# Two attention layers with top-k and expert stages on one core: the last sum on other engines, key halves and scores reordered, norms by a negated mean

### What does this kernel compute?

```python
x = x + L0_xattn(layernorm(x), ctx)   # 16 heads; softmax over the 32 largest scores of 361
x = x + L0_ffn(layernorm(x))          # 8 experts, 2 per token, and a shared one
x = x + L1_xattn(layernorm(x), ctx)   # 16 heads with rotary keys and queries; softmax over all 361
x = x + L1_ffn(layernorm(x))          # weights and tokens rounded to a 6-bit grid, then x @ W.T + bias
```

### What was edited?

Who does the last sum, where two pieces of TensorE work stand, and how a norm is written.

The last sum X4 = (feed-forward result in PSUM bank PB) + X3 was VectorE's in half tick 54. On all steps but the last, ScalarE now copies the bank to X4 in tick 26, and POOL adds X3 in tick 27; VectorE waits for the earlier sum before it writes X3 again. The first half of the second attention's keys (`k1a`) goes from the head of tick 0 to its end, and ScalarE reads it in tick 1. In tick 26 the second attention's scores go ahead of the weighted sums and the transposes. The norms on POOL make a negated mean by one more small operation, and then add and multiply where they subtracted and multiplied.

```diff
+        minus_mean = sb("minus_mean", [TOK, 4])
+        SOONER = (26, 28)
 # TensorE
+            def first_keys(st, mid):
+                if st.off == 1:
+                    pe.wait_ge(late_loaded, 16 * N_LATE)
+                pe.wait_ge(ctx1_loaded, mid.n(16, 16))
+                keys(A, PA, st, "k1a", "wk1", 0, ctxT1).then_inc(A.full, 1)
             def work(st, k):
                 if mid:
-                    if k == 0:
-                        if st.off == 1:
-                            pe.wait_ge(late_loaded, 16 * N_LATE)
-                        pe.wait_ge(ctx1_loaded, mid.n(16, 16))
-                        keys(A, PA, st, "k1a", "wk1", 0, ctxT1).then_inc(A.full, 1)
                     if k == 1:
                         keys(B, PB, st, "k1b", "wk1", 1, ctxT1).then_inc(B.full, 1)
...
-                    if b1 and alone(b1):
+                    if b1 and (alone(b1) or k in SOONER):
                         scores1(st, b1, s1_of(st, k)[0])
                     if k % 2 == 0:
                         weighted1(st, k)
...
-                    if b1 and not alone(b1):
+                    if b1 and not alone(b1) and k not in SOONER:
                         scores1(st, b1, s1_of(st, k)[0])
+                    if mid and k == 0:
+                        first_keys(st, mid)
 # ScalarE
-                    if k == 0:
+                    if k == 1:
                         wait(act, k1_ready, mid.n(KC))
                         read(A, st, "k1a", [(KP[:, 0, :], PA[:, 0:KEYS], None)])
-                    if k == 1:
                         read(B, st, "k1b", [(KP[:, 1, :], PB[:, 0:KEYS], None)])
...
+                if tail and k == 26 and st.off != LAST_STEP:
+                    act.wait_ge(stored, tail.n(16, 16))
+                    read(B, st, "ff", [(X4[tail.par][:, :], PB[0:TOK, 0:DM], None)])
 # VectorE
                     if h == 17 + d:
                         B.wait_full(dve, st, "out1")
+                        wait(dve, x4_ready, tail.n(1))
                         nc.vector.tensor_tensor(X3[:, :], PB[0:TOK, 0:DM], X2[tail.par][:, :], ALU.add).then_inc(B.free, 1)
...
-                    if h == 54:
+                    if h == 54 and st.off == LAST_STEP:
                         B.wait_full(dve, st, "ff")
-                        dve.wait_ge(x3b_ready, tail.n(1, 1))
+                        dve.wait_ge(x3b_ready, 1)
                         dve.wait_ge(stored, tail.n(16, 16))
                         nc.vector.tensor_tensor(X4[tail.par][:, :], PB[0:TOK, 0:DM], X3[:, :], ALU.add).then_inc(B.free, 1)
-                    if h == 55:
+                    if h == 55 and st.off == LAST_STEP:
                         B.wait_read(dve, st, "ff")
                         dve.sem_inc(x4_ready, 1)
 # POOL
                 m = link(nc.gpsimd.tensor_scalar(rstd[:, n:n + 1], mv[:, n, 1:2], 1e-5, None, ALU.add))
+                link(nc.gpsimd.tensor_scalar(minus_mean[:, n:n + 1], mv[:, n, 0:1], -1.0, 1.0, ALU.mult, ALU.mult))
                 linked(m)
...
-                nc.gpsimd.tensor_scalar(XN[n][:, :], x, mv[:, n, 0:1], rstd[:, n:n + 1], ALU.subtract, ALU.mult).then_inc(xn_ready[n], 1)
+                nc.gpsimd.tensor_scalar(XN[n][:, :], x, minus_mean[:, n:n + 1], rstd[:, n:n + 1], ALU.add, ALU.mult).then_inc(xn_ready[n], 1)
...
-                            nc.gpsimd.tensor_tensor(X3[:, :], X3[:, :], bff[:, :], ALU.add).then_inc(x3b_ready, 1)
+                            marks["b"] = link(nc.gpsimd.tensor_tensor(X3[:, :], X3[:, :], bff[:, :], ALU.add))
+                            if st.off == LAST_STEP:
+                                linked(marks["b"])
+                                gp.sem_inc(x3b_ready, 1)
...
+                        if k == 27 and st.off != LAST_STEP:
+                            B.wait_read(gp, st, "ff")
+                            linked(marks["b"])
+                            nc.gpsimd.tensor_tensor(X4[tail.par][:, :], X4[tail.par][:, :], X3[:, :], ALU.add).then_inc(x4_ready, 1)
```

### Where does the old version spend its time?

One profiled execution on the slowest core, in us unless ns is written; L12 is line 12 of the kernel. 1 busy time (PEld: TensorE's weight loads), 2 busy tenths in 40 slices (PEclk: granted clock), 3 DMA queues, 4 the chain that ended last, 5 costly groups with the idle time before them and its releaser, 6 DMA issues.

```text
span 1085.4 us, 26018 instructions
## 1 busy us (share of the span) xinstructions
PE 950.0 (88%) x8388; PEld 650.3 (60%) x8388; DVE 990.3 (91%) x3198; ACT 741.1 (68%) x1659; POOL 747.5 (69%) x1136
## 2 busy tenths in 40 slices
PE   5678799999999999999999999999999999888884
PEld 3345565666666666666666666666666666555642
DVE  4999999999999999999999999999999999995443
ACT  2657577686868767686867767686776768675651
POOL 3836665776868777777877777686877777676430
PEclk8778899999999999999999999999999999999996
DMA  7330100001010100101010000101010010000000
GB/s 236 97 96 18 33 18 19 20 15 40 16 40 16 36 9 14 38 15 40 15 37 19 23 20 15 40 15 41 15 36 15 8 37 15 23 14 23 2 8 8
DMA packets 25983, 33.84 MB, mean 31 GB/s; under 512 B 3538, under 2 KB 23290, under 8 KB 25850
## 3 DMA queue, kind: packets, MB, share of 16 engines
q1 hardware_dynamic: 25146, 31.91, 9.6%
q10 hardware_dynamic: 704, 0.27, 0.1%
HBM read 22.98 MB, written 1.64 MB: 23 GB/s over the span
## 4 chain that ended last, share of the span: by engine, by line
DVE 60%; PE 17%; issue 13%; POOL 5%; ACT 3%; DMA 1%; DVEq 0%; ACTq 0%; POOLq 0%; another core or an unknown queue 0%; SPq 0%
DVE R L1307 24%; DVE V L1286 23%; PE PA L501 6%; DVE nb L1190 5%; PE S L501 3%; PE PB L501 2%; PE TB L552 2%; POOL XN L1358 2%; POOL WT L1389 1%; DVE stats L1085 1%; PE C L501 1%; POOL rstd L1354 1%; DVE CX L1097 1%; PE S0a L501 1%; ACT ER L892 1%
## 5 line engine op out<-in xcount | busy, mean ns | idle before, releaser
L1307 DVE MATCH_REPLACE8 R<-V,R 128x361 f32<-128x361 f32 (+1 forms) x624 | 317.9, 514 | 0.0
L1286 DVE MAX8 V<-R 128x8 f32<-128x361 f32 (+1 forms) x624 | 299.6, 516 | 3.0
L1389 POOL TENSOR_TENSOR WT<-E,ER 128x361 f32<-128x361 f32 (+1 forms) x208 | 198.8, 961 | 79.4 <-ACT ER L892 77.5
L861 ACT ACTIVATE PT<-TB 128x384 f32<-128x384 f32 (+1 forms) x403 | 193.2, 479 | 73.6 <-PE TB L552 72.4
L501 PE MATMUL S<-K,QB 128*128 128x361 f32 (+1 forms) x420 | 161.7, 472 | 0.0
L552 PE MATMUL TB<-ident_sb,WT 128*128 128x128 f32 (+1 forms) x624 | 106.4, 281 | 22.7 <-POOL WT L1389 19.8
L1190 DVE TENSOR_REDUCE nb<-S 128x1 f32<-128x361 f32 (+1 forms) x195 | 100.4, 515 | 28.3 <-PE S L501 28.2
L892 ACT ACTIVATE ER<-R,nb 128x361 f32<-128x361 f32 (+1 forms) x208 | 123.0, 595 | 3.9 <-DVE R L1307 3.9
L1052 ACT ACTIVATE E<-S,nb 128x361 f32<-128x361 f32 (+1 forms) x195 | 109.9, 564 | 21.9 <-DVE nb L1190 20.7
L552 PE MATMUL TB<-ident_sb,E 128*128 128x128 f32 (+1 forms) x585 | 98.4, 277 | 26.2 <-ACT E L1052 15.9
L552 PEld LDWEIGHTS TB<-ident_sb,WT 128*128 128x128 f32 (+1 forms) x624 | 73.7, 146 | 54.8 <-issue 27.1
(11 more groups left out here) (177 smaller groups left out, 2161.2 us busy)
## 6 DMA issues: line engine op xcount, KB each, us to landing
ctxT<-in_ctxT SPq DMA_DIRECT2D x32, 361.0 KB, 3.1
KS<-KP SPq DMA_DIRECT2D x32, 180.5 KB, 2.2
PT<-in_w_up SPq DMA_DIRECT2D x4, 704.0 KB, 6.0
PT<-in_w_down SPq DMA_DIRECT2D x8, 256.0 KB, 4.0
Xin<-in_x SPq DMA_DIRECT2D x16, 100.0 KB
QR<-QR SPq DMA_DIRECT2D x32, 50.0 KB, 1.8
out<-X SPq DMA_DIRECT2D x16, 100.0 KB
PT<-in_w_down SPq DMA_DIRECT2D x8, 96.0 KB, 4.2
```

The source lines that it names most:

```text
L861: last = nc.scalar.activation(dst, src, func if bias is None else ACT.Identity, **({} if bias is None else {"bias": bias}))
L1286: ins = nc.vector.max(out=V8[0:n, q, r, :], in_=src)
L1307: ins = nc.vector.match_replace(out=r_of(t)[0:n, :], in_to_replace=V8[0:n, q, r, :], in_values=src, imm_value=GONE)
L1389: nc.gpsimd.tensor_tensor(WT[q][0:n, 0:KEYS], E[ebuf(b, t)][0:n, :], ER[q][0:n, :], ALU.subtract).then_inc(w0_ready, 1)
```

### How long did it take before?

| what | before |
|---|---|
| median of 3 runs | 1090.4 us (1090.01 to 1092.2) |
| profiled execution: time, span | 1087.23 us, 1085.4 us |
| busy share of the span: PE, DVE, ACT, POOL | 88%, 91%, 68%, 69% |
| one steady step, 559.90 to 617.50 us: PE, DVE, ACT, POOL busy | 53.25, 56.72, 42.39, 43.79 us of 57.60 |
| the chain that ended last | DVE 60%, PE 17%, issue 13%, POOL 5% |
| POOL's normalising operation (L1358, subtract then multiply, 100x256) | 1235 ns each, 58.1 us for 47 |
| POOL's multiply-only operation on 100x256 (L388) | 407 ns each |
| POOL's addition on 100x256 (L1467) | 726 ns each |

### What did the forecast say?

VectorE was taken to set the pace, busy 56.72 of 57.60 us a step. Gains of 0.45 + 0.46 us over 13 steps made 12 us; less a little for TensorE waits, 1079 us was predicted, between 1073.5 and 1086.5.

### Faster or slower?

The kernel needs nearly the same time, 0.24% less.

| what | before | after |
|---|---|---|
| median of 12 runs each, taken together | 1091.14 us (1089.28 to 1092.72) | 1088.24 us (1085.45 to 1091.65) |
| ratio of the runs after to those before | | 0.9976, 95% interval 0.9965 to 0.9986 |
| profiled execution: time, span | 1087.23 us, 1085.4 us | 1088.00 us, 1085.7 us |
| steady step, from one 64-row maximum to the next | 61.95 us | 61.78 us |
| filling, up to the first such maximum | 188.1 us | 190.5 us |

The change makes the kernel 0.24% faster, where about 1% was forecast (1090.4 to 1079 us). The two profiled executions are equally long, as the filling took 2.4 us more in the one after; the steady step is what can be compared closely.

A forecast was written before the change was run, and what follows sets the result against it.

The forecast's parts named there:

- the last sum's addition: Sum X4 leaves VectorE on 15 of 16 batches: about 0.2 us a step comes free, less than its 0.40 us.
- The scores of tick 26: Put ahead of three transposes, they end 0.3 to 0.5 us sooner; of 0.45 + 0.2 us some 0.45 is kept.
- The wait for the last, 64-row tile: At the seam between steps: with the first key half behind that tile's scores, VectorE's wait of 0.46 us goes.
- POOL's norm: A quicker norm helps the transposes ahead of tick 26's scores: 407 ns against 1235, if an addition first is as quick.
- The copy that ScalarE took on and the addition that POOL took on: About 0.35 and 0.73 us, falling on engines with over 13 us spare per step.
- 0.45 + 0.46 = about 0.9 us a step, over the 13 steps: Gains at the seam, over steps holding both a first and a last stage: 12 us in all.
- waits on TensorE: A little taken off the gain for waits that reappear on TensorE, busy for 53 of 57.6 us.
- uncovers nothing on VectorE: First key half, 1.45 us of TensorE, moved behind the last tile's scores: no new VectorE wait, and 0.46 us go.
- The strongest way to slower: Later key halves push the first attention's next scores behind VectorE's need: net 3 us lost, 1093 us; chance of slower 0.05.

### Why was the prediction wrong?

The prediction saw the direction (the runs after took 0.9976 of the time before, interval 0.9965 to 0.9986) and put the gain at four times its size: 12 us, a time of 1079 us and at most 1086.5, against 1088.24 measured.

**What was right.** That the last sum's addition, taken off VectorE, frees about 0.2 us of its list and not 0.40: measured 0.22. The scores of tick 26 come sooner and leave a part of their wait: measured 0.22 us less, together near the 0.45 that the prediction kept. The wait for the last, 64-row tile, 0.46 us, goes with VectorE arriving sooner still: 0.54. POOL's norm got quicker, if not by all that was hoped (407 ns): its normalising operation takes 548 ns for 1235, and the negated mean 191; POOL is busy 718.5 us for 747.5. The copy that ScalarE took on and the addition that POOL took on cost nothing visible.

**The step that failed** is the sum: "0.45 + 0.46 = about 0.9 us a step, over the 13 steps", with only "a little" taken off for waits on TensorE, "busy for 53 of 57.6 us". This counts what VectorE gains at the seam between two steps as a gain of the step, as if VectorE's list set the pace all through it. VectorE did gain 0.98 us a step at the seam, and the step became 0.17 us shorter. The rest, 0.81 us, it gave back before the next seam, because TensorE's list had no such room. With it fell the claim that the first key half of the second attention, moved behind the last tile's scores, "uncovers nothing on VectorE": it makes TensorE's list at the seam longer. Two things hid how little room it had. The stretch of 57.60 us is not a whole step: a step is 61.95 us, in which TensorE is busy for 57.35. And the 4.6 us that remain are waits for ScalarE and POOL at fixed places in TensorE's order (ten of 0.24 to 0.67 us are 4.2 of them), and no reserve. The kernel before already shows it in tick 19, where the trace notes no wait:

```profile
662.67 0.77 PE L501 MATMUL S<-K,QB 128*128 128x361 f32 x2
...
662.97 0.52 DVE L1307 MATCH_REPLACE8 R<-V,R 128x361 f32<-128x361 f32 x1
663.48 0.53 DVE L1190 TENSOR_REDUCE nb<-S 128x1 f32<-128x361 f32 x1
```

The scores end at 663.44 and VectorE takes their maximum at 663.48; its operations otherwise follow each other at 0.44 us from such a replacement, and here at 0.51. The maximum starts 0.04 us after the scores' end, just as it does where it is on record as waiting 0.57 us for them (scores to 665.62, maximum at 665.66, with two short operations of VectorE and an addition of POOL moved apart). So TensorE delivered 0.07 us late there already, in the middle of a step that looks like VectorE's alone. Some of that lateness was VectorE's own doing: TensorE's weight loads (PEld), too, waited in tick 5 for VectorE's normalised sums, in the kernel before for 9.1 us in 14 times (us in total, times, longest):

```profile
PEld PB L575 <- DVE CX L1097: 9.1, 14, 1.5
```

With the change 1.7 us in 2 times are left of it: the transposes of these sums come 0.32 us sooner after the first attention's scores of tick 2. TensorE's stretch from those scores to the end of the scores of tick 18 fell from 40.30 to 39.98 us. This 0.32 us, less the 0.16 by which TensorE's stretch at the seam grew (table below), is the 0.17 us by which the step got shorter. So a few tenths of a microsecond was all the room that TensorE's list had; with VectorE early by nearly a microsecond, tick 19 is where it waits.

**The main cause, shown.** After the change TensorE's in-order list sets the step, and not VectorE's: with two of VectorE's operations kept clear of POOL, VectorE was 0.47 us ahead in mid-step and the step stayed at 61.78 us; with one of the two parts of the second key half left out, TensorE's stretch at the seam was 0.61 us shorter and the step 0.60, in eight of twelve steps. The kernel has two loops of nearly equal length. In one, VectorE works from the last tile's maximum to tick 24, and then waits at the seam for the last tile's scores, which come through POOL's norm and TensorE's list. In the other, TensorE, with ScalarE's copies in between, works from the seam to the scores of tick 18, and VectorE only between ticks 19 and 23. Shortening the first lets the second show, at 61.78 us. A piece of the chain that ended last in the changed kernel (start, us, what) shows the second loop closing:

```profile
664.87 0.62 PE S L504 x2
665.97 0.62 DVE V L1296 x2
...
674.75 0.45 DVE nb L1200
675.22 0.57 ACT E L1061
675.84 0.55 PE TB L555 x3
676.38 0.61 PE S L504 x2
...
684.72 1.41 PE PA L504 x4
686.13 1.22 PE PB L504 x4
687.35 0.50 PE S0b L504
```

In the kernel before, the chain lies on VectorE all the way from the last tile's maximum to tick 24, but for one microsecond of ScalarE. Then it goes over POOL's norm, whose normalising operation alone takes 1.25 us, and over TensorE's list at the seam:

```profile
672.71 0.44 DVE nb L1190
...
674.32 0.95 POOL WT L1389
...
676.36 1.25 POOL XN L1358
...
677.65 0.39 PE PA L575 x2
...
682.53 0.48 PE TB L552 x3
683.00 0.77 PE S L501 x2
683.79 0.53 DVE nb L1190
684.32 0.87 DVE V L1286 x2
685.19 1.01 DVE R L1307 x2
```

TensorE's seam, counted from the start of the transposes that follow ScalarE's exponential in tick 24 to the start of the first attention's scores of tick 2, has the same length in every steady step of a run, so it can be set against the step:

| kernel | TensorE's seam, us | step, us | VectorE's waits for the last two tiles, us |
|---|---|---|---|
| before | 11.29 (673.80 to 685.10) | 61.95 | 0.46 and 0.46 |
| changed | 11.45 (675.84 to 687.28) | 61.78 | 0.23 and none |
| changed, key half at the head again | 11.19 | 61.86 | 0.24 and 0.79 |
| changed, one of two parts of the second key half left out | 10.84 | 61.18 (eight of twelve steps) | 0.23 and none |
| changed, scores and key half ahead of the sums | 12.42 | 62.72 | 0.23 and none |

From the changed kernel on, the step follows TensorE's seam nearly one to one: 0.61 us less there made the step 0.60 shorter, 0.97 us more made it 0.94 longer. The change makes that seam 0.16 us longer. The key half at the head of tick 0 had filled the time in which TensorE else waits for ScalarE's copy ahead of the weighted sums, 0.67 us in the changed kernel; in return a wait of 0.25 us for ScalarE's read of the queries went, and smaller gaps. One of these is the norm's: TensorE's transposes of it start 0.39 us after the scores ahead of them, and 0.51 in the kernel before.

With the key half put back at the head alone the step was 61.86 us, so its move is worth 0.08 us a step and not 0.46, and the whole kernel was no slower: 0.9957 of the time before (0.9942 to 0.9972) against the changed kernel's 0.9976. There VectorE's other two gains (0.21 us where the addition left, 0.22 at tick 26's tile) came as predicted, and 0.33 of them went into a longer wait for the last tile. What is left, 0.09 us a step, is about the 0.10 by which TensorE's seam is shorter than in the kernel before. So even at the seam those two gains counted only as far as TensorE's list let the last tile's scores come.

**The rival that fell.** VectorE could still have set the pace. In the changed kernel two short operations of VectorE lengthened from 0.27 to 0.62 and 0.37 us beside POOL, 0.45 us a step, more than half of the 0.81 us that was missing of the gain. With POOL's addition and one of the two moved, so that both kept clear of POOL, at 0.28 and 0.29 us, the step stayed at 61.78 and VectorE waited 0.47 us longer in tick 19. They stood in a wait and cost nothing.

**The strongest way to slower**, that late key halves hold back the first attention's scores, did not come as told: these scores end at 688.15 us in the changed kernel, and VectorE takes them up at 689.04. What came late is the sums that TensorE turns behind them, by 0.15 us. With the last tile's scores and the key half ahead of the weighted sums, these scores wait 1.12 us for ScalarE's exponential of the tile before and TensorE's seam is another 0.97 us longer; VectorE then waits 0.71 us a step for the turned sums, and the kernel took 1098.67 us.

**What stays open.** The steady part explains 2.2 us of the medians' 2.9. Filling and drain differ by some 2 us between two profiles of the same kernel, so the rest, and whether the changed filling is longer, is not settled. The addition's move, the earlier scores and the quicker norm were not run each by itself; that the 0.10 us of the seam is the norm's is read from the traces and not shown by a run. A third loop is near: with part of the second key half left out, four of twelve steps took 0.29 to 0.70 us longer, as the DMA of the queries came late to POOL.

### What carries over to other kernels?

Before a wait of the pacing engine is counted as gain, follow the engine it waits for through a whole period: where it hands over again just in time (0.07 us late here), the gain ends. Idle time of an in-order engine (4.6 us of 61.95) is no reserve when it lies in waits for others, and a piece of work moved away may have been what filled such a wait. Two traces set side by side from one fixed event to the next, with the lead of each operation, show where a gain is given back.

### What did the runs show of the hardware?

Short operations of VectorE were held up beside long ones of POOL. The masking operation on 100x256 elements takes 0.27 us by itself. In the changed kernel it starts while an addition of POOL runs, and ends 0.16 us after it:

```profile
657.10 0.73 POOL L1510 TENSOR_TENSOR Xin<-Xin,bo_sb 100x256 f32<-100x256 f32 x1
657.37 0.62 DVE L1148 TENSOR_SCALAR QW<-QW 100x256 int32<-100x256 int32 x1
```

With that addition moved it took 0.28 us at the same place, and the next short operation 0.73 us beside one of POOL of 0.95. The Trainium skill, in "SBUF — State Buffer", section "Who interferes with whom", says that VectorE's fast two-port forms and POOL hold a common port pair one at a time, and that the second to come is blocked outright. The trace agrees that the second has to wait, if not that it waits to the very end: VectorE's operation took 0.35 us longer than by itself, where the addition had still 0.46 us to run. The MAX8, MATCH_REPLACE8 and maximum operations around it took 0.51 to 0.53 us there and show no such lengthening.

POOL's time for an operation with two steps (the second a product) on 100x256 elements depended on the first step: 1235 ns with a subtraction of a value per row, 548 with an addition of one, and 407 with a product by constants.
